# Expert numbers loaded four at a time into TensorE's registers, and a regrouped last normalisation, in a decoder layer

**Trace summary.** How to read it: one execution, slowest core, us unless ns; L and a number is a source line. 1 busy time by engine, 2 the same in 40 slices (tenths; PEclk the granted TensorE clock), 3 DMA queues, 4 the chain that set the end, 5 groups by cost and what they waited for, 6 DMA issues and landing times.

```text
span 683.0 us, 25734 instructions
## 1 busy us (share of the span) xinstructions
PE 640.5 (94%) x10344; PEld 545.9 (80%) x10344; DVE 539.1 (79%) x1386; ACT 418.0 (61%) x1002; POOL 314.9 (46%) x320
## 2 busy tenths in 40 slices
PE   6999999999799999999999999998989999999990
PEld 3777777778699999999999988997867787777870
DVE  7899999974688878787888899877567555787796
ACT  3677776652666666666666656666565555555664
POOL 4457666534433334332222123777403741775572
PEclk9999999997999999999999999999999999999996
DMA  8322121000400000000000000111421335333124
GB/s 260 91 64 65 47 64 53 3 3 5 131 11 25 26 25 26 19 9 11 10 11 10 11 11 10 37 36 33 128 71 48 113 100 157 84 85 91 50 55 142
DMA packets 52067, 38.11 MB, mean 56 GB/s; under 512 B 3952, under 2 KB 48496, under 8 KB 51952
## 3 DMA queue, kind: packets, MB, share of 16 engines
q1 hardware_dynamic: 47856, 28.07, 14.1%
q0 software_dynamic: 4096, 8.40, 4.2%
HBM read 19.94 MB, written 16.52 MB: 53 GB/s over the span
## 4 chain that ended last, share of the span: by engine, by line
PE 81%; DVE 13%; ACT 3%; issue 2%; ACTq 0%; POOL 0%; DVEq 0%; POOLq 0%
PE banks L1203 5%; PE banks L1052 5%; PE banks L1025 5%; PE banks L170 5%; PE banks L1026 4%; PE banks L1027 4%; PE banks L226 4%; PE banks L1062 4%; PE banks L147 3%; PE banks L1204 3%; PE banks L1184 3%; PE banks L1182 3%; PE banks L1183 3%; PE banks L1193 3%; DVE ca_top L1299 3%; PE banks L1073 3%
## 5 line engine op out<-in xcount | busy, mean ns | idle before, releaser
L1729 POOL TENSOR_TENSOR ca_prob<-ca_prob,ca_rsum 128x1024 f32<-128x1024 f32 x32 | 60.9, 1904 | 161.9 <-DVE ca_rsum L1311 161.8
L322 POOL TENSOR_TENSOR sa_prob<-sa_logit,sa_top 128x512 f32<-128x512 f32 x64 | 65.4, 1044 | 57.1 <-DVE sa_top L270 54.1
L578 POOL DMA_INDIRECT x_sorted<-act,rt_pos x64 | 62.1, 971 | 53.0 <-DVE rt_pos L563 34.9
L1753 POOL DMA_INDIRECT ff_back<-y_sorted,rt_pos x64 | 61.1, 955 | 50.5 <-DMA y_sorted<-ff_rows 31.6
L1025 PE MATMUL banks<-ca_t_hi,ca_wqk 128*128 128x256 f32 x256 | 77.8, 304 | 3.5 <-issue 2.0
L1026 PE MATMUL banks<-ca_t_hi,ca_wqk 128*128 128x256 f32 x256 | 73.3, 286 | 0.0
L1027 PE MATMUL banks<-ca_t_lo,ca_wqk 128*128 128x256 f32 x256 | 73.3, 286 | 0.0
L1657 ACT ACTIVATE ff_ht<-banks 128x256 f32<-128x256 f32 x110 | 42.3, 385 | 50.4 <-PE banks L1193 50.1
L1588 ACT ACTIVATE ca_o<-banks 128x512 fp32r<-128x512 f32 x64 | 34.8, 596 | 49.8 <-PE banks L1073 49.8
L1203 PEld LDWEIGHTS banks<-w,ff_ht 128*128 128x128 f32 x220 | 33.2, 188 | 39.8 <-issue 29.8
L1415 DVE TENSOR_TENSOR ff_hidden<-ff_gated,banks 128x256 f32<-128x256 f32 x110 | 45.8, 416 | 22.5 <-ACT ff_gated L1651 20.8
(11 more groups left out here) (224 smaller groups left out, 1958.3 us busy)
## 6 DMA issues: line engine op xcount, KB each, us to landing
x_sorted<-zeros SPq DMA_DIRECT2D x9, 512.0 KB, 3.0
ff_rows<-x_sorted SPq DMA_DIRECT2D x8, 512.0 KB, 6.9
y_sorted<-ff_rows SPq DMA_DIRECT2D x8, 512.0 KB, 3.5
ca_cn<-in_ctx SPq DMA_DIRECT2D x16, 128.0 KB, 2.2
ca_w_raw<-in_L_ffn_We SPq DMA_DIRECT2D x16, 128.0 KB, 2.2
w<-in_L_ffn_We SPq DMA_DIRECT2D x2, 512.0 KB, 5.2
x_sorted<-act,rt_pos POOLq DMA_INDIRECT x64, 2.2
ff_back<-y_sorted,rt_pos POOLq DMA_INDIRECT x64, 2.6
```

Of the source, the lines that this page charges most:

```text
L322: nc.gpsimd.tensor_tensor(heads(prob[:, i % 2, part]), heads(logit[:, i % 2, part]), over_keys(top[:, i % 2, hs]), ALU.subtract).then_inc( ...
L578: nc.gpsimd.indirect_dma_start(h["x"], bass.IndirectOffsetOnAxis(h["pos"][:, k, at:at + 1], 0), act[:, t, :], None).then_inc(h["sent"], 16)
L1729: nc.gpsimd.tensor_tensor(heads(prob[:, p, :]), heads(prob[:, p, :]), over_keys(rsum[:, p, :]), ALU.mult).then_inc(s["norm"], 1)
L1753: nc.gpsimd.indirect_dma_start(back[half][:, kth, t, :], None, h["y"], bass.IndirectOffsetOnAxis(h["pos"][:, kth, t:t + 1], 0)).then_inc(h ...
```

**Timings so far.**

- median of three runs: 684.26 us
- the profiled execution: 684.76 us, span 683.0 us
- TensorE busy: 640.5 us (94%)
- VectorE busy: 539.1 us (79%)
- ScalarE busy: 418.0 us (61%)
- GpSimd busy: 314.9 us (46%)
- chain that ended last: PE 81%, DVE 13%, ACT 3%, issue 2%

**Task.**

```python
x = _layernorm(x + attn(x, Wqkv, Wout))
x = _layernorm(x + xattn(x, ctx, ctx, Wq, bq, Wk, bk, Wv, bv, Wu, bu))
x = _layernorm(x + ffn(x, Wg, Ws1, Ws3, Ws2, We1, We3, We2))

# ffn: D = 128, hidden 256, 8 routed experts (2 per token), 1 shared
gates = sigmoid(xf @ Wg)
vals, idx = top_k(gates, 2)
vals = vals / vals.sum(axis=-1, keepdims=True)
shared = (silu(xf @ Ws1) * (xf @ Ws3)) @ Ws2
routed = sum over the two experts e of  val_e * ((silu(xf @ We1[e]) * (xf @ We3[e])) @ We2[e])
out = (shared + routed) / 3
```

**Patch.** There are two parts. TensorE's sequencer now loads the numbers of four routed blocks with one load at every fourth block of a half (20 loads for 78 blocks), into registers that live for four blocks; the tests at run time that a number lies between 0 and 8 are left out. In the last normalisation the second group is tiles 10 to 23 (it was 10 to 25) and the third tiles 24 to 29 (it was 26 to 29). VectorE does its Newton step at step N + 1, ahead of the routed sum of that step, and no more at N + 2, after it. ScalarE writes all 14 results of the second group; of the third VectorE writes tiles 28 and 29. N is 110, the number of blocks.

```diff
+PE_ENGINE = mybir.EngineType.PE
...
-    LAST = [range(0, FRONT), range(FRONT, 26), range(26, 30), range(30, 32)]
-    BY_DVE = [(), tuple(range(20, 26)), (29,), (31,)]
+    LAST = [range(0, FRONT), range(FRONT, 24), range(24, 30), range(30, 32)]
+    BY_DVE = [(), (), (28, 29), (31,)]
...
-    ROOT_AT = [N + 2, N + 7, N + 11]
-    X3_DVE_AT = {N + 3: (20, 21), N + 4: (22,), N + 5: (23, 24), N + 6: (25,), N + 7: (29,), N + 11: (31,)}
+    ROOT_AT = [N + 1, N + 7, N + 11]
+    X3_DVE_AT = {N + 8: (28, 29), N + 11: (31,)}
...
                 half, _, _, b = where(n)
                 if b == 0:
                     pe.wait_ge(halves[half]["gates"], SORTED)
-                return pe.value_load(halves[half]["expert"][0:1, b:b + 1], min_val=0, max_val=E)
+                if b % 4 == 0:
+                    numbers = halves[half]["expert"][0:1, b:min(b + 4, BLOCKS[half])]
+                    _, loaded[half] = nc.values_load_multi_w_load_instructions(numbers, engines=(PE_ENGINE,))
+                return nc.s_assert_within(loaded[half][b % 4], 0, E, skip_runtime_bounds_check_because="the number counts the experts, of E, whose blocks end at or before this one")
...
             rows_in(1)
+            loaded = {}
             e = {0: expert(0)}
...
+                if n == N + 1:
+                    z_root(1)
                 if n in ROUTED_AT:
                     routed(ROUTED_AT.index(n))
...
-                if n in ROOT_AT:
+                if n in ROOT_AT[1:]:
                     z_root(ROOT_AT.index(n) + 1)
                 for u in X3_DVE_AT.get(n, ()):
                     x3(u)
```

**After the run.** About level: a run takes 0.42% less time than it did.

The changed kernel takes 681.84 us (median of 9 runs, 681.13 to 683.75) beside 684.97 us for the kernel before (9 runs, 683.40 to 686.62). The ratio is 0.9958, 95% interval 0.9946 to 0.9970: 2 to 4 us faster. The prediction was 676.5 us with a range of 672 to 681.

The account below looks back on a forecast made before the run. TensorE was taken to set the pace: 7.1 us from routed blocks plus 2 us from sorting blocks, less about 1 us of waiting, leaves 8 us. With 0.3 us lost at the end, 684.3 - 8 + 0.3 = 676.5 us, range 672 to 681.

Parts of the forecast that it names:

- three quarters of the excess over 1.49 us go: TensorE's routed blocks 29 to 88, period 1.65 us against 1.49 us at best: 59 x 0.16 x 0.75 = 7.1 us saved.
- queued work hides most of a load: TensorE's routed blocks: queued products hide most, not all, of the 471 ns for load, register operations and assertion.
- The allowance for the sorting blocks: Blocks 10 to 28, where VectorE's sorting sets most of the period: 2 us allowed as gain.
- The 1 us for GpSimd's gathers and the sent rows: GpSimd's gathers and the second half's sent rows keep their pace; a faster TensorE waits about 1 us for them.
- The end: Last normalisation: ScalarE's 14 results, 5.5 us, hold back its second root and use up the earlier start; 0.3 us lost.
- The rival of a load four times as dear: Four-register load takes 1.2 us, queued products hide 0.7 us, ScalarE's end adds a microsecond: 686 us; slower given 0.03.

**Why the prediction was wrong.**

**Faster, and by the part that was named: right in direction, wrong in size.** The forecast was 676.5 us (its terms give 676.6), 8 us less; the kernel took 681.84 us beside 684.97 us, ratio 0.9958 (0.9946 to 0.9970), about 3 us less.

**The step that failed: "three quarters of the excess over 1.49 us go".** The prediction took the excess of the routed blocks' period (1.65 us from block 29 to 88) over the best one (1.49 us) as the price of the register loads and tests, and let three quarters of it go, 7.1 us. The same 59 blocks gained 97.44 - (626.61 - 530.75) = 1.6 us. The excess was real, and most of it came from the sequencer: with every load and every register taken out, so that each block takes a fixed expert's weights, the kernel took 675.09 us beside 684.47 us, blocks 10 to 88 took 124.8 us instead of 133.7 us, and those 59 blocks 7.6 us less. But the load and the tests, 471 ns a block, were not all that the sequencer did there, and the change took out only a small part of what it cost.

**The main cause: what the change leaves in each block costs more than what it removes.** It removed 58 loads and the tests, 2.0 us from block 10 to 88, and left 6.9 us. In every routed block the sequencer also works out four addresses of weights from the number, 46 + 32 + 46 + 46 = 170 ns, before and after the change. With the changed kernel's 20 loads kept and that arithmetic cut from 312 instructions to 20 (nearly all products then take a fixed expert's weights), blocks 10 to 88 fell from 131.7 to 127.85 us: 3.9 us. 1.4 us of this stand in five blocks next to loads that were also shorter in that run, so the arithmetic's own share is 2.4 to 3.9 us. Of the 3.1 us that were then left over the kernel without loads, 1.2 us were a load's (one stop, at block 50); the other 1.9 us stand in the blocks that kept one arithmetic instruction, 1.59 us in place of 1.47, while the blocks with an ordinary load took 1.47 us. So the arithmetic has 4.3 to 5.8 us of the 6.9, and slow loads the rest. The one instruction counts because it stands right behind the wait for what ScalarE writes for `down`: from the end of that write to the first weights it is 0.23 us with it and 0.11 us without. With two loads in all and the addresses worked out once (most blocks then take another expert's weights than they should), blocks 10 to 88 took 125.3 us and the kernel 676.35 us beside 684.13 us, about the time that was forecast, but with the arithmetic gone and not only the loads. These rows of arithmetic stood in the trace of the kernel before; I read the load's line and not the lines of the products.

**Four numbers a load gained 1.6 us and lost it again.** With one number a load and no tests, 78 loads, the kernel took 681.31 us, and blocks 10 to 88 took 131.69 us, the same as with 20 loads (131.71); with the same end, one number a load and the tests they took 133.8 us. Removing the tests alone, 169 ns a block, is thus the net gain of 2.0 us. Four at a time brought 0.3 us in blocks 10 to 29 and 1.3 us in 29 to 49, and lost 1.5 us in blocks 49 to 53, where one load took 2222 ns and TensorE stood for 1.49 us. The slow loads did not become rarer in proportion to the loads: 8 of 78 were over 600 ns before, and 7 of 20 after. The fast ones had been hidden behind the products in the queue. The prediction had said that queued work hides most of a load; it still put a price on what was left.

**The allowance for the sorting blocks.** 2 us were allowed for blocks 10 to 28; they gained 0.4 us. Even without any load or register they gained only 1.3 us, so something else sets their pace; that it is VectorE's sorting, as the prediction said, fits but was not tried.

**The 1 us for GpSimd's gathers and the sent rows.** It was taken off because a faster TensorE would wait for them. No such wait shows: blocks 88 to 109 took 33.26 us after 33.21.

**The ceiling in the second half.** The prediction priced all 59 blocks against 1.49 us. In blocks 61 to 88 the period never fell below 1.58 us in any run, the same as in the shared blocks that have no load (1.58 us, a figure that the prediction itself used). So of the 27 x 0.18 us there, only 2.35 us were to be had at all, and 0.5 us came.

**The end: right.** A loss of 0.3 us was forecast, since ScalarE's 14 results take 5.5 us and use up the earlier start. They took 5.49 us. With the new end alone the kernel took 683.87 us beside 684.47 us, ratio 0.9999 (0.9982 to 1.0016), and the trace has 0.1 to 0.2 us more from the last block to the end. With the loads alone it took 682.84 us, ratio 0.9971 (0.9957 to 0.9986).

**The rival of a load four times as dear.** The route to a slower kernel needed a load of four registers to take 1.2 us. It took 365 ns in the middle, 328 at the least; only one load was longer than 1 us, and it had three numbers.

**What stays open.** Why some loads are slow isn't settled, but the traces show two things that go with it. The first is the store of finished rows. In the kernel before, all 8 loads of over 600 ns start while SyncE's store of a chunk of rows (about eight blocks) to DRAM is in flight, mostly around 1 us after its issue; of the 61 loads outside these stores none is over 600 ns. But 9 loads during a store are shorter, down to 295 ns. One store's issue and the load behind it:

```profile
542.72 0.36 SPq L951 DMA_DIRECT2D y_sorted<-ff_rows  x1
```

```profile
L1160 PEldq TENSOR_LOAD <-rt_expert x1: 922/922/922, 543.6 to 543.6; - x1
```

The second is the number of registers. A half of 43 or 35 blocks doesn't divide by four, so the last load of each half has three numbers. These two took 2222 and 775 ns, and 2172 and 772, and 2122 and 772 in the other two traces with 20 loads; those of 775 and 772 ns had no store in flight. The first of them is the load of block 50's number, which also falls into a store and reads of up to 512 KB each:

```profile
L1163 PEldq TENSOR_LOAD <-rt_expert x1: 2222/2222/2222, 561.3 to 561.3; - x1
...
L1163 PEldq TENSOR_LOAD <-rt_expert x1: 775/775/775, 620.0 to 620.0; - x1
```

No run moved a store or gave the last load four numbers, so neither is shown as the cause. A refill of instructions was the other idea; the Trainium skill (Runtime: NRT & Kernel Launch, section Instruction fetch mechanics) says that instructions are refilled in blocks of 256 and that crossing into the next is mostly hidden. The kernel without loads agrees with the second part: blocks 29 to 61 all ran within 1.46 to 1.49 us. Whether a load meets a refill is an idea that no run here tested.

**What to carry to other kernels.**

When products take their operands by a register, count all that the sequencer does between two of them, the address arithmetic of each product included, and not the load alone; one row, the weight loads' wait for "issue" (29.8 us in 77 waits before, 27.9 us after), tells whether the sequencer still holds the engine. It doesn't tell what can be saved: without any load or register it fell to 1.3 us, but the wait for ScalarE at the same place rose from 7.0 to 24.7 us, and blocks 10 to 88 gained 6.9 us. What the sequencer does right behind a wait counted most here, and what it does while queued products still run least; working out an address ahead of the wait is the thing to try first, and no run here tried it. Where one number serves several blocks, keeping its addresses in registers is worth more than loading more numbers at a time: here taking most of the 170 ns of arithmetic out of each of 78 blocks was worth up to 3.9 us, and the tests 2.0 us. Price such a saving stretch by stretch, against the fastest period that the other engines allow there.

**What was not expected of the hardware.**

- One load of four numbers takes hardly longer than one of a single number: 365 against 302 ns in the middle, and 328 to 383 ns for 11 of the 18 with four. The Trainium skill (DMA: Bandwidth & Descriptors, section Latency and other measured facts) gives a floor of about 600 ns and says that the compiler unrolls by four to spread it. The measurement differs on the first, as half of the single loads here took 302 ns or less; four numbers at a time saved 58 loads and no time on balance.
- A load of 333 ns is hidden and 46 ns of arithmetic are not. With the other arithmetic gone, the block with such a load took 1.47 us, and the one with a single address instruction ahead of its `down` 1.59 us. The load runs while the products before it still run. The address instruction stands right behind the wait for ScalarE, and with it the way from ScalarE's write to the first weights is 0.12 us longer.
- The arithmetic shows in every second block. In the changed kernel the periods that end at an even block from 30 to 48 are 1.56 to 1.59 us and those that end at an odd one from 31 to 49 are 1.48 to 1.51 us, whether a load falls into them or not. With the arithmetic gone or worked out once the pattern goes too. Why it is every second block isn't known.
